# A two-layer graph network: the passage between gather rounds written out, with three slots and a staggered VectorE

### Which function is being tuned?

```python
    attn_sum = jax.ops.segment_sum(edge_attn_exp.T, dst, num_segments=N)
    attn_norm = edge_attn_exp / (attn_sum[dst].T + 1e-10)
    weighted_h = attn_norm[..., None] * h[:, src]
    out = jax.ops.segment_sum(weighted_h.transpose(1, 0, 2), dst, num_segments=N)
    out = out.reshape(N, H * F_OUT)
    return out + x                       # layer 0
...
x = _layernorm(x + layer0(x))            # (x - m) / sqrt(v + 1e-5)
x = _layernorm(x + layer1(x))
```

### What was edited?

Batches are a list `FINISH` of 26 in three slots, and the loops are written out. TensorE transposes `sums` where it lies, without ScalarE's copies. The denominators come from a matmul of `heads` with a constant `den_mix` (2 on the diagonal of the heads, 2e-10 on the guard's row), so the attention comes out halved; the residual sum is then x + att/2, and the norm's epsilon becomes a quarter of it. VectorE's multiply reads PSUM and writes `res1` in SBUF; its program order is attention(i), moments of i-1, shift of i-2. On ScalarE the root of batch b+1 stands ahead of the scaling and the store of b. The exponential over the guard row is done in two pieces ahead of the batches. POOL has no work in the passage, but the constants (`den_mix`, `eps4_col`) are made there at the start of the kernel.

```diff
     T0, T1 = 2, 4
+    FINISH = [Batch(b, b % 3, b // 3, b * T1 * P, T1, P) for b in range(FULL_TILES // T1)]
+    for t in range(FULL_TILES // T1 * T1, FULL_TILES + 1):
+        b = len(FINISH)
+        FINISH.append(Batch(b, b % 3, b // 3, t * P, 1, P if t < FULL_TILES else LAST_NODES))
+    assert len(FINISH) >= 6
+
+    def stored(sems, eng):
+
+        for s in range(3):
+            eng.wait_ge(sems[s], 16 * len(range(s, len(FINISH), 3)))
 
...
@@ -305,10 +317,8 @@
         due = hot[1][0:1, 0:2 * TURNS - LAG]
 
         take = carve(work)
-        sums_tile = [take(T1 * D).rearrange("p (k n) -> p k n", k=KB) for s in (0, 1)]
-        x_res = [take(T1 * D).rearrange("p (t f) -> p t f", t=T1) for s in (0, 1)]
-        res1 = [take(T1 * D).rearrange("p (t f) -> p t f", t=T1) for s in (0, 1)]
-        heads_tile = [hot[s][:, 0:T1 * P] for s in (0, 1)]
+        x_res = [take(T1 * D).rearrange("p (t f) -> p t f", t=T1) for s in (0, 1, 2)]
+        res1 = [take(T1 * D).rearrange("p (t f) -> p t f", t=T1) for s in (0, 1, 2)]
 
         take = carve(heads)
         w_now = take(CPAD)
...
@@ -463,12 +473,11 @@
 
             sp.wait_ge(R[0]["added"], GROUPS)
 
-            def load_res(bt):
-                at_least(sp, p1_y, bt.b - 1)
+            for bt in FINISH:
+                at_least(sp, p1_y, bt.b - 2)
                 sp.dma_start(x_res[bt.slot][0:bt.rows, 0:bt.tiles, :], nodes(x, bt)).then_inc(p1_x[bt.slot], 16)
-            over_batches(sp, T1, load_res)
-
...
@@ -696,32 +711,21 @@
             last = TAIL[-1].slot
             act.activation(pos_max[:, :], neg_max[last][:, :], ACT.Copy, scale=-1.0).then_inc(pos_ready, 1)
             act.wait_ge(pos_ready, 1)
-            EARLY = 4 * T1 * P
+            EARLY = 2 * T1 * P
 
             def guard(n0, n1):
 
                 row = heads[REC:REC + 1, n0:n1]
                 act.activation(row, row, ACT.Exp, bias=pos_max[REC:REC + 1, 0:1]).then_inc(pos_ready, 1)
             guard(0, EARLY)
-            act.wait_ge(pos_ready, 2)
-
-            def copy_tile(bt):
-                at_least(act, p1_turned, bt.b - 1)
-                act.sem_inc(waited, 1)
-                n = (bt.tiles - 1) * P + bt.rows
-                act.activation(sums_tile[bt.slot][:, :, 0:n], sums3[:, :, bass.ds(bt.n0, n)], ACT.Copy).then_inc(p1_copied, 1)
-                act.activation(heads_tile[bt.slot][0:REC + 1, 0:n], heads[0:REC + 1, bass.ds(bt.n0, n)], ACT.Copy).then_inc(p1_copied, 1)
-                if isinstance(bt.b, int) and bt.b == 3:
-
-                    guard(EARLY, N)
-                    act.wait_ge(pos_ready, 3)
-
-            def root_var(var_ready, done):
+            guard(EARLY, N)
+
+            def root_var(var_ready, done, eps):
 
                 def step(bt):
                     s, n, t = bt.slot, bt.rows, bt.tiles
                     act.wait_ge(var_ready, bt.b + 1)
-                    act.activation(dev_c[s][0:n, 0:t], mv_c[s][0:n, 0:t, 1], ACT.Sqrt, bias=eps_col[0:n, 0:1]).then_inc(done, 1)
+                    act.activation(dev_c[s][0:n, 0:t], mv_c[s][0:n, 0:t, 1], ACT.Sqrt, bias=eps[0:n, 0:1]).then_inc(done, 1)
                 return step
 
             def scale_rows(res, shift_ready, done):
@@ -740,12 +744,15 @@
                     act.wait_ge(row_ready, bt.b + 1)
                     act.dma_start(nodes(table, bt), res[bt.slot][0:bt.rows, 0:bt.tiles, :]).then_inc(out_sem[bt.slot], 16)
                 return step
-            norm1 = (root_var(p1_var, p1_dev), scale_rows(res1, p1_shift, p1_row), store(p1_row, table2, res1, p1_out))
-
-            def finish_rows(bt):
+            norm1 = (scale_rows(res1, p1_shift, p1_row), store(p1_row, table2, res1, p1_out))
+            root_var1 = root_var(p1_var, p1_dev, eps4_col)
+            act.wait_ge(mix_ok, 3)
+            root_var1(FINISH[0])
+            for bt in FINISH:
+                if bt.b + 1 < len(FINISH):
+                    root_var1(FINISH[bt.b + 1])
                 for step in norm1:
                     step(bt)
-            over_batches_ahead(act, T1, copy_tile, finish_rows)
 
             act.activation(iota_p, iota_f[:, :], ACT.Copy).then_inc(iota_ok, 1)
             act.wait_ge(weights_in, 16 * 9)
...
@@ -970,17 +977,21 @@
             by_windows(pe, attend_windows, attend_plain)
 
 
-            def turn_sums(bt):
-                pe.wait_ge(p1_copied, 2 * bt.b + 2)
-                at_least(pe, p1_y, bt.b - 1)
-                n, s = bt.rows, bt.slot
+            pe.wait_ge(R[0]["added"], GROUPS)
+            pe.wait_ge(mix_ok, 3)
+            for bt in FINISH:
+                n, s = bt.rows, bt.b % 2
+                at_least(pe, p1_att, bt.b - 1)
                 for t in range(bt.tiles):
+                    at = bt.n0 + t * P
                     for k in range(KB):
-                        pe.transpose(wide[s][0:n, t * D + k * P:t * D + (k + 1) * P], sums_tile[s][:, k, t * P:t * P + n], ident[:, :])
-                    mm = pe.transpose(banks[4 + s][0:n, t * (REC + 1):(t + 1) * (REC + 1)], heads_tile[s][0:REC + 1, t * P:t * P + n],
-                                      ident[0:REC + 1, 0:REC + 1])
+                        pe.transpose(wide[s][0:n, t * D + k * P:t * D + (k + 1) * P], sums3[:, k, at:at + n], ident[:, :])
+                pe.wait_ge(pos_ready, 2 if bt.b < 2 else 3)
+                for t in range(bt.tiles):
+                    at = bt.n0 + t * P
+                    mm = pe.matmul(banks[4 + s][0:n, t * H:(t + 1) * H], heads[0:REC + 1, at:at + n], den_mix[:, :],
+                                   start=True, stop=True)
                 mm.then_inc(p1_turned, 1)
-            over_batches(pe, T1, turn_sums)
 
 
             pe.wait_ge(weights_in, 16 * 9)
...
@@ -1338,47 +1349,36 @@
             def attention(bt):
 
                 n, s, t = bt.rows, bt.slot, bt.tiles
-                k = bt.b * 4
-                hv = banks[4 + s][0:n, 0:t * (REC + 1)].rearrange("p (t r) -> p t r", t=t)
-                rcp = rcp_c[s][0:n, 0:t * H].rearrange("p (t h) -> p t h", t=t)
-                att = wide[s][0:n, 0:t * D].rearrange("p (a o) -> p a o", o=HD)
+                den = banks[4 + bt.b % 2][0:n, 0:t * H]
+                rcp = rcp_c[s][0:n, 0:t * H]
                 dve.wait_ge(p1_turned, bt.b + 1)
-
-                dve.tensor_copy(guard_c[s][0:n, 0:t], hv[:, :, REC]).then_inc(p1_chain, 1)
-                dve.wait_ge(p1_chain, k + 1)
-                dve.scalar_tensor_tensor(out=rcp, in0=guard_c[s][0:n, 0:t].unsqueeze(2).broadcast_to((n, t, H)), scalar=1e-10,
-                                         in1=hv[:, :, 0:H], op0=ALU.mult, op1=ALU.add).then_inc(p1_chain, 1)
-                dve.wait_ge(p1_chain, k + 2)
-                dve.reciprocal(rcp, rcp).then_inc(p1_chain, 1)
-                dve.wait_ge(p1_chain, k + 3)
-                dve.tensor_tensor(att, att, rcp_c[s][0:n, 0:t * H].unsqueeze(2).broadcast_to((n, t * H, HD)), ALU.mult).then_inc(p1_att, 1)
-
-            def residual(bt):
-
+                dve.reciprocal(rcp, den).then_inc(p1_rcp, 1)
+                at_least(dve, p1_out[s], 16 * bt.turn)
+                dve.wait_ge(p1_rcp, bt.b + 1)
+                dve.tensor_tensor(res1[s][0:n, 0:t, :].rearrange("p t (h o) -> p (t h) o", o=HD),
+                                  wide[bt.b % 2][0:n, 0:t * D].rearrange("p (a o) -> p a o", o=HD),
+                                  rcp.unsqueeze(2).broadcast_to((n, t * H, HD)), ALU.mult).then_inc(p1_att, 1)
+
+            def moments1(bt):
                 n, s, t = bt.rows, bt.slot, bt.tiles
-                at_least(dve, p1_out[s], 16 * bt.turn)
+                y = res1[s][0:n, 0:t, :]
                 dve.wait_ge(p1_x[s], 16 * (bt.turn + 1))
                 dve.wait_ge(p1_att, bt.b + 1)
-                dve.scalar_tensor_tensor(out=res1[s][0:n, 0:t, :], in0=x_res[s][0:n, 0:t, :], scalar=2.0,
-                                         in1=wide[s][0:n, 0:t * D].rearrange("p (t f) -> p t f", t=t),
-                                         op0=ALU.mult, op1=ALU.add).then_inc(p1_y, 1)
+                dve.tensor_tensor(y, x_res[s][0:n, 0:t, :], y, ALU.add).then_inc(p1_y, 1)
                 dve.wait_ge(p1_y, bt.b + 1)
-                moments(bt, res1, p1_chain, bt.b * 4 + 3, p1_var)
+                moments(bt, res1, p1_chain, bt.b, p1_var)
             shift1 = shift(p1_dev, p1_rstd, p1_shift)
 
-            def finish1(bt):
-                attention(bt)
-                if bt.slot == 1:
-
-                    shift1(bt._replace(b=bt.b - 1, slot=0, rows=P))
-                residual(bt)
-                if bt.slot == 1:
-                    shift1(bt)
-            over_batches(dve, T1, finish1)
-
-
-            dve.wait_ge(p1_turned, batches(T1))
-            dve.wait_ge(p1_copied, 2 * batches(T1))
+            for i in range(len(FINISH) + 2):
+                if i < len(FINISH):
+                    attention(FINISH[i])
+                if 0 < i <= len(FINISH):
+                    moments1(FINISH[i - 1])
```

(44 more changed lines are left out.)

### What does the profiler show before the change?

One profiled execution on the slowest core, in us unless ns is written; L12 is line 12 of the kernel. 1 busy time (PEld: TensorE's weight loads), 2 busy tenths in 40 slices (PEclk: granted clock), 3 DMA queues, 4 the chain that ended last, 5 costly groups with the idle time before them and its releaser, 6 DMA issues.

```text
span 6717.0 us, 95802 instructions
## 1 busy us (share of the span) xinstructions
PE 4523.7 (67%) x19770; PEld 2630.3 (39%) x19770; DVE 2938.3 (44%) x8885; ACT 1421.6 (21%) x3844; POOL 4757.5 (71%) x5001
## 2 busy tenths in 40 slices
PE   7567777767777646776777777776666666666665
PEld 5344444444444323444444444443333333333333
DVE  4555555555555474333333333334444444444444
ACT  1233333333333351111111111111111111111111
POOL 0677777777777507777777777776777777777776
PEclk9788888888888757888888887887777777777777
DMA  5344444444444353333333333333444444444443
GB/s 164 95 109 109 109 109 108 109 108 109 108 109 108 84 169 109 111 111 111 111 111 111 111 111 111 111 111 93 117 117 117 117 117 117 117 117 118 117 117 98
DMA packets 391354, 758.36 MB, mean 113 GB/s; under 512 B 137655, under 2 KB 231672, under 8 KB 391318
## 3 DMA queue, kind: packets, MB, share of 16 engines
q0 software_dynamic: 239136, 659.92, 35.0%
q10 hardware_dynamic: 70462, 52.75, 2.5%
q1 hardware_dynamic: 81720, 45.29, 2.4%
HBM read 704.52 MB, written 53.05 MB: 113 GB/s over the span
## 4 chain that ended last, share of the span: by engine, by line
PE 30%; POOL 28%; issue 21%; DMA 10%; DVE 8%; DVEq 2%; ACT 1%; ACTq 1%; POOLq 0%; SPq 0%
POOL work L537 28%; PE wide L883 24%; DMA work<-table,idx 9%; DVE hot L1399 2%; PE wide L1012 2%; DVEq L1163 1%; PE wide L895 1%; PE wide L857 1%; DMA table_dst<-work 1%; DMA table<-work 1%; PE wide L918 1%; DVE sums L1454 1%; DVE turned_top L1220 0%; DVE score L1210 0%; DVE leaky L1212 0%
## 5 line engine op out<-in xcount | busy, mean ns | idle before, releaser
L537 POOL DMA_INDIRECT work<-table,idx x4983 | 4724.2, 948 | 1767.8 <-issue 1654.3
L883 PE MATMUL wide<-work,hot 128*64 128x256 f32 (+1 forms) x9966 | 3205.8, 485 | 1177.0 <-DMA work<-table,idx 749.0
L883 PEld LDWEIGHTS wide<-work,hot 128*64 128x64 f32 x9966 | 1652.3, 175 | 2408.6 <-issue 1670.2
L1412 DVE TENSOR_TENSOR sums<-sums,wide 128x128 f32 x832 | 240.2, 289 | 1909.2 <-PE wide L895 1723.2
L618 ACT ACTIVATE group_sums<-wide 64x256 f32<-64x256 f32 (+1 forms) x1248 | 471.4, 378 | 2561.3 <-PE wide L883 2558.8
L1399 DVE TENSOR_SCALAR hot<-wide,rel_cols,heads 128x64 f32<-128x64 f32 x3322 | 862.7, 335 | 107.1 <-DVE sums L1412 103.9
L895 PE MATMUL wide<-ident,group_sums 64*128 64x64 f32 x2496 | 409.6, 244 | 199.1 <-ACT group_sums L618 175.1
L1233 DVE TENSOR_TENSOR work<-work,wide 128x1024 f32<-128x1024 f32 x416 | 481.3, 1212 | 2.4 <-ACT wide L646 2.4
L895 PEld LDWEIGHTS wide<-ident,group_sums 64*128 64x128 f32 x2496 | 247.4, 138 | 530.5 <-issue 503.0
L595 ACT ACTIVATE idx<-idx_cols 128x12 int32 (+1 forms) x420 | 86.5, 207 | 1335.5 <-DMA work<-table,idx 1314.7
L1012 PE MATMUL wide<-heads 128*91 128x256 f32 x1104 | 308.0, 402 | 8.7 <-DVE heads L1419 8.6
(11 more groups left out here) (128 smaller groups left out, 2751.0 us busy)
## 6 DMA issues: line engine op xcount, KB each, us to landing
work<-table,idx POOLq DMA_INDIRECT x4983
table<-work ACTq DMA_DIRECT2D x48, 264.0 KB, 2.4
heads<-table SPq DMA_DIRECT2D x137, 91.0 KB
table<-heads ACTq DMA_DIRECT2D x137, 91.0 KB
out<-heads ACTq DMA_DIRECT2D x137, 91.0 KB
work<-in_x SPq DMA_DIRECT2D x48, 256.0 KB, 2.7
work<-in_x SPq DMA_DIRECT2D x24, 512.0 KB, 3.5
table<-work ACTq DMA_DIRECT2D x24, 512.0 KB, 4.0
```

The costliest lines, as they stand in the source:

```text
L537: pool.indirect_dma_start(gathered(blk.slot, widths[r])[0:blk.rows, c, :], None, tables[r], bass.IndirectOffsetOnAxis(ap=idx[blk.slot][0:b ...
L883: mm = pe.matmul(banks[2 + half][0:WINDOW, 0:widths[r]], hot[blk.slot][0:rows, c * WINDOW:(c + 1) * WINDOW], gathered(blk.slot, widths[r]) ...
L1412: dve.tensor_tensor(win, win, new, ALU.add).then_inc(R[r]["added"], 1)
```

### How fast was the old version?

| | |
|---|---|
| time, median of 3 runs | 6713.61 us (6709.79 to 6714.46) |
| time of the profiled execution | 6719.56 us |
| its span | 6717.0 us |
| busy over the span | POOL 71%, PE 67%, DVE 44%, ACT 21% |
| passage, from the first work after round 0 (2324.21 us) to POOL's first gather of round 1 (2498.34 us) | 174.1 us |
| POOL idle before that gather | 193.74 us |
| stretch 2346 to 2418 us, 72 us inside the passage | DVE 60.53, ACT 47.73, PE 40.13 us busy; granted TensorE clock 0.50; DMA share 0.53, 171 GB/s |
| stretch 2240 to 2280 us, 40 us of round 0 | POOL 30.25, PE 27.63, DVE 19.48 us busy; granted clock 0.87 |

### What was predicted before the run?

A serial loop per batch through multiply, scaling and store was taken to bound the passage: 21 batches at some 11.2, perhaps 10.9 us, about 231 us against 125, +106; with small changes 6714 + 100 gives 6814 us, range 6792 to 6832.

### What happened to the run time?

New time over old: 1.0111, so slower.

The changed kernel takes 6785.48 us (median of 4 runs, 6784.43 to 6789.15) against 6711.70 us before (4 runs); the ratio is 1.0111, with a 95% interval of 1.0093 to 1.0128. It is 73.8 us slower: the direction and the mechanism of the prediction held, its size of +100 us and its range, from 6792 us, did not. The ratios given with the experiments are to 14 executions of the kernel before, with a median of 6715.97 us. One of the ten executions of the kernel whose sum writes the rows took 16,623 us, in a slow state, and counts in no ratio.

The account below looks back on a forecast made before the run.

Parts of the forecast that it names:

- its size of +100 us: Whole kernel: 100 us added to 6714 us, giving 6814 us; slower by over 0.2% had chance 0.92.
- the passage is on the path in full: Between gather rounds 1 and 2: POOL, which paces the rest by issuing gathers, stands idle for the whole passage.
- nothing hides scaling and store: Each batch: multiply(i) needs store(i-3), whose shift was VectorE's last work; handover, scaling and store take 6.6 us together.
- The size of the loop, 11.2 us: One batch step in the passage: 6.6 us up to the store's landing plus about 4.6 us, some 11.2 us.
- the 4.20 us: Store in the batch loop: 4.20 us to the landing, one term of the 6.6 us.
- granted it 0.3 us: Batch loop: perhaps 10.9 us instead of 11.2, as the store overlaps less with the loads of x.
- 2.24: Batch loop: 2.24 us to the end of scaling, after a 0.20 us handover.
- 4.6: VectorE in the loop: multiply 1.2, sum 1.23, statistics 1.56, aggregate 0.4, reciprocal 0.2, about 4.6 us.
- The sum of the prediction, 231 us: From the fourth batch on: 21 full batches take about 231 us where 125 passed before, +106 us.
- the start and the end "change that by a few us": Batches 0 and 1 without copies, the later exponential, and the single tiles at the end: a few us.
- The other side named: Store and scaling hidden after all, VectorE's 5.1 us a batch the pace: 6690 us; faster by over 0.2%: chance 0.06.

### Why was the prediction right in kind and wrong in size?

- **The main cause.** The changed kernel is 73.8 us slower (6785.48 against 6711.70 us, ratio 1.0111) because the multiply now writes the result rows, so that it waits for the store of the batch three back, and the shift of that batch was the last of its arithmetic that VectorE did before. VectorE sat idle 114.9 us in 23 such waits, where it had waited 9.4 us for stores in the kernel before, and a batch took 9.67 us where 5.94 had passed. With a fourth result slot (and two of x for three) the waits fell to 5.2 us, a batch to 5.06 us and the kernel to 6681.5 us, 0.5% faster than before the change (ratio 0.9949, 0.9932 to 0.9966). With three slots and the wait moved back to the sum alone, the kernel took 6718.3 us, and the waits for stores were 7.8 us.
- **That the passage is on the path in full: right.** POOL's idle time before its first gather of round 1 grew by 74.3 us (193.74 to 268.03), and from that gather to the end it is 4218.7 us before and 4216.0 after.
- **That nothing hides scaling and store, a closed serial loop per batch: right.** The trace has it link by link, from store to multiply, sum, statistics and aggregate, and on to scaling and the next store. One link came in that was not named: the last before the scaling is ScalarE's root of the next batch, which ended 0.08 us after the shift, so it cost next to nothing. With the shift put ahead of the moments, and the root behind the store, the kernel took 6739.1 us and the loop 7.6 us.
- **The size of the loop, 11.2 us, "perhaps 10.9": wrong; this is the step that failed.** It measured 9.67 us. Its terms add to 11.24 us, and the same terms measured 9.70 in the step read. The store was entered with the 4.20 us, waking of the waiter included, that it takes in the kernel before, and measured 2.98 (2349.74 to 2352.72 us): 1.22 of the 1.54 us that are missing. Of these, 1.04 lie in the transfer (2.96 us for 4.00) and 0.18 in the waking. In the kernel before, the load of x is issued about 1 us ahead of the store and shares the DMA with it. In the slower loop the load goes out at 2345.40 us, takes 3.3 us and has landed when the store starts at 2349.74 us. With the load held back until the store's start, the store took 5.3 us, the batch 12.0 us, and the kernel 6831.8 us; with the shift put ahead of the moments the load went out 1.0 us ahead of the store again, and the store took 3.9. Traffic as such does not explain the 1.04 us: from 2360 to 2440 us the kernel whose sum writes the rows moved 161 GB/s, and its store took 2.9 us; the kernel before moved 177 GB/s, and with the shift ahead it was 145 with a store of 3.9. The kernel before was not run with its load moved, so that the load's lead is what made its store longer is carried over from these runs and not shown on it. The prediction named this effect and granted it 0.3 us. The rest is scaling up to the store's issue, 2.10 us in place of 2.24, and VectorE's share, from the multiply up to the shift, 4.42 in place of 4.6.
- **The sum.** 21 batches x 9.67 us = 203 us, less 125 before, is +78 us, and measured is +74. The sum of the prediction, 231 us, had 11.0 us a batch. With the right loop it would have come within a few us. That the start and the end "change that by a few us" held only for the two together: the start gave back 11.2 us, and the end, where the first single tile's multiply waits 8.56 us for a store, cost 11.2 us more than before. That they cancel is luck.
- **The other side named, VectorE's 5.1 us as the pace and 6690 us:** not this kernel's, but close to what it shows with a fourth result slot, 5.06 us and 6681.5 us. The savings of the change (no copies on ScalarE, two small operations fewer on VectorE, no pairing) are real, and hidden by one wait.

### What carries over to other kernels?

In a staggered loop on one engine, count for each wait how much work of that engine lies between the last thing the awaited chain needs from it and the wait itself; with three slots and a lag of two it was next to nothing here, and a slot more or a reordering of two calls gave back 104 or 46 us. When a multiply and a sum in place are exchanged for a multiply that writes the output buffer, the wait for that buffer's store moves a full stage earlier. And take a transfer's duration from a place where its neighbours run as they will after the change: a loop that gets slower also empties the queues around it.

### What did the runs show of the hardware?

The store of 512 KB took very different times with the load of x of the same size on the other queue. Medians from issue to landing over a stretch inside the passage, and the issue of the load against the store in the steps read:

| kernel | load issued | store, us |
|---|---|---|
| changed kernel | 4.3 us ahead, landed before | 2.9 |
| sum writes the rows | 2.3 us behind | 2.9 |
| four slots | 0.6 us behind | 3.2 |
| before the change, the batches in the chain | about 1 us ahead | 4.0 |
| shift first | 1.0 us ahead | 3.9 |
| load held back | together (0.05 us behind) | 5.3 |

Issued together they cost most; a store 0.6 us ahead of the load hardly feels it. The rows bear out what the Trainium skill states on the page "DMA: Bandwidth & Descriptors", section "Issuing engines are not separate DMA queues": transfers issued from different engines run on the same DMA engines and interleave. That page also fits a transfer's duration, for those that GpSimd issues, by about 2.0 us fixed and the bytes over 436 GB/s (section "Anatomy of one DMA — SWDGE (gpsimd) path"). An estimate by it for 512 KB is 3.2 us, and the undisturbed store, which ScalarE issues, measured 2.9.

The denominators by matmul cost TensorE more than the transposes they replace: in the view by line, 8 matmuls of a mean 360 ns for four tiles (1.87 us in the timeline, as they overlap) against 4 of 313 ns. This was off the path in the changed kernel and on it, with 1.82 of 6.60 us, where the sum wrote the rows.

And whether VectorE's multiply of 128x1024 writes to PSUM in place (1232 ns) or from PSUM to SBUF (1225 ns) made no difference.
